# The second tap of C's convolution on ScalarE and GpSimd, and a later load of one weight

**Profile.** How to read it: one execution, slowest core, us unless ns; L and a number is a source line. 1 busy time by engine, 2 the same in 40 slices (tenths; PEclk the granted TensorE clock), 3 DMA queues, 4 the chain that set the end, 5 groups by cost and what they waited for, 6 DMA issues and landing times.

```text
span 1270.5 us, 20796 instructions
## 1 busy us (share of the span) xinstructions
PE 1022.7 (80%) x8076; PEld 613.6 (48%) x8076; DVE 730.2 (57%) x1509; ACT 466.3 (37%) x803; POOL 391.5 (31%) x451
## 2 busy tenths in 40 slices
PE   4798998999899995799986969669734593977895
PEld 2455555555555654464653648446621332533442
DVE  1596898779868885214332233154537656766653
ACT  3445643554464453213110213225415244372210
POOL 1436064534634460202124020650162402202211
PEclk9899999999999997899988989879867786987676
DMA  7201114112102231300001054521020000000000
GB/s 274 73 27 43 40 51 144 35 46 73 36 21 77 74 88 29 135 1 1 0 26 42 0 146 125 182 80 49 26 87 0 1 0 1 17 1 1 17 17 17
DMA packets 52528, 66.69 MB, mean 52 GB/s; under 512 B 16976, under 2 KB 38096, under 8 KB 51792
## 3 DMA queue, kind: packets, MB, share of 16 engines
q1 hardware_dynamic: 48928, 55.40, 13.9%
q0 software_dynamic: 3504, 9.97, 2.7%
HBM read 49.22 MB, written 15.60 MB: 51 GB/s over the span
## 4 chain that ended last, share of the span: by engine, by line
PE 43%; issue 19%; DVE 17%; POOL 10%; DMA 4%; SPq 3%; ACT 3%; POOLq 0%; DVEq 0%; ACTq 0%
PE bank L395 28%; PE dots_mem L395 6%; DVE area L927 4%; DVE stats L935 2%; POOL wide L1316 2%; DVE rowB L927 2%; SPq L1392 2%; POOL X L1332 2%; POOL sorted_rows L1303 2%; PE bank L604 2%; POOL area L1322 1%; PE dots_mem L477 1%; PE bank L483 1%; DMA quad_mem<-sorted_rows 1%; PE bank L495 1%
## 5 line engine op out<-in xcount | busy, mean ns | idle before, releaser
L395 PE MATMUL bank<-hT,w_in 128*128 128x512 f32 x576 | 269.1, 613 | 8.3 <-DVE rowB L927 7.4
L927 DVE SCALAR_TENSOR_TENSOR area<-bank,params,area 128x511 f32<-128x511 f32 (+2 forms) x225 | 164.9, 740 | 31.7 <-ACT area L702 31.5
L395 PEld LDWEIGHTS bank<-hT,w_in 128*128 128x128 f32 x576 | 107.7, 196 | 124.8 <-issue 112.0
L927 DVE SCALAR_TENSOR_TENSOR rowB<-bank,params,rowB 128x511 f32<-128x511 f32 (+2 forms) x192 | 142.2, 741 | 39.3 <-ACT rowB L702 39.0
L1253 POOL TENSOR_TENSOR area<-area,consts 128x512 f32<-128x512 f32 x64 | 82.6, 1290 | 178.7 <-DMA area<-cum_rows 178.4
L1243 POOL TENSOR_SCALAR stats<-stats 128x4 f32<-128x4 f32 x40 | 8.2, 204 | 356.9 <-DVE stats L939 315.1
L702 ACT ACTIVATE rowB<-bank,params 128x512 f32<-128x512 f32 x64 | 49.6, 776 | 100.1 <-PE bank L395 100.1
L702 ACT ACTIVATE area<-bank,params 128x512 f32<-128x512 f32 x75 | 58.2, 777 | 71.3 <-PE bank L395 71.3
L1322 POOL TENSOR_TENSOR area<-area 128x512 f32<-128x512 f32 x16 | 25.1, 1595 | 152.6 <-DVE area L1192 152.6
L1258 POOL TENSOR_TENSOR area<-area,smalls 128x512 f32<-128x512 f32 x64 | 68.8, 1074 | 5.0
L395 PE MATMUL bank<-y_mem,area 128*128 128x256 f32 x128 | 36.3, 453 | 39.7 <-POOL area L1322 39.7
(11 more groups left out here) (248 smaller groups left out, 1876.7 us busy)
## 6 DMA issues: line engine op xcount, KB each, us to landing
area<-cum_rows SPq DMA_DIRECT2D x128, 128.0 KB, 3.1
quad_mem<-sorted_rows SPq DMA_DIRECT2D x22, 256.0 KB, 3.3
expert_rows<-quad_mem SPq DMA_DIRECT2D x22, 256.0 KB, 2.1
w_in<-in_w_in SPq DMA_DIRECT2D x9, 512.0 KB, 7.5
sorted_rows<-quad_mem SPq DMA_DIRECT2D x1, 2944.0 KB, 11.7
X<-in_x SPq DMA_DIRECT2D x4, 512.0 KB, 10.5
quad_mem<-cum_rows SPq DMA_DIRECT2D x16, 128.0 KB, 3.4
y_mem<-quad_mem SPq DMA_DIRECT2D x128, 16.0 KB, 1.9
```

The costliest lines, as they stand in the source:

```text
L395: ins = e.matmul(psum[:, cols], lhsT, rhs, start=(i == 0), stop=(i == len(pairs) - 1))
L927: ins = e.scalar_tensor_tensor(out=dst[:, s:SEQ], in0=banks[b][:, 0:SEQ - s], scalar=w(TAPS - 1 - s), in1=dst[:, s:SEQ], op0=ALU.mult, op1 ...
```

**Starting point.**

- median of 3 runs: 1272.47 us (1270.32 to 1273.17)
- the profiled execution: 1272.3 us, span 1270.5 us
- mean granted TensorE clock: 0.886
- busy TensorE, VectorE, ScalarE, GpSimd: 1022.7, 730.2, 466.3, 391.5 us

**Computes.**

```python
def causal_conv1d(x, w, b):
    K = w.shape[1]      # 4 taps
    y = lax.conv_general_dilated(x, transpose(w)[:, None, :], (1,), padding=[(K - 1, 0)],
                                 feature_group_count=x.shape[-1], ...)
    return y + b

zxbcdt = u @ in_proj_w.T
xBC = causal_conv1d(zxbcdt[..., D_INNER:D_INNER + CONV_DIM], conv_w, conv_b)
x, Bm, Cm = ...                                   # 32 heads, 64 states each for Bm and Cm
cb = einsum('bcihn,bcjhn->bcijh', Cr, Br)         # dot products of C and B within a chunk
scores = where(mask, seg * cb, 0.0)
y_intra = einsum('bcijh,bcjhp->bcihp', scores, xr)
S = einsum('bcqh,bcqhn,bcqhp->bchnp', decay_to_end, Br, xr)   # states, then a scan over chunks
y_inter = einsum('bcqh,bcqhn,bchnp->bcqhp', exp(cum), Cr, Hprev)
```

**Change tried.** For C the second tap is no longer one operation of VectorE: ScalarE writes the product of the bank and the tap's weight to a buffer of its own (`second`, two of them, in the memory of the feed-forward's last weight `w_down`), and GpSimd adds that to `rowC`. VectorE's order in a pair becomes B1, B2, C2, B3, C3. `w_down` is loaded after the last pair, as its memory is in use until then.

```diff
+        second = [down_mem[:, i * SEQ:(i + 1) * SEQ] for i in range(2)]
...
# scalar, proj
+                        if name == "C" and u >= 2:
+                            e.wait_ge(second_added, u - 1)
                         conv_start(("proj" + name, u), (rowB[u % 2] if name == "B" else rowC[u % 8])[:, :],
                                    param("conv_w", ct * TAPS + TAPS - 1), param("conv_b", ct))
+                    psum, _ = wait_written(e, "projC", u)
+                    e.activation(second[u % 2][:, 0:SEQ - 1], psum[:, 0:SEQ - 1], ACT.Copy,
+                                 scale=param("conv_w", ct * TAPS + TAPS - 2)).then_inc(second_done, 1)
...
# vector, proj
-                    conv_taps(CONV[piece], [(("projB", u), rowB[u % 2],
-                                             lambda s: param("conv_w", (KD + m) * TAPS + s)),
-                                            (("projC", u), rowC[u % 8],
-                                             lambda s: param("conv_w", (KD + PAIRS + m) * TAPS + s))])
+                    def tap(name, dst, ct, s):
+                        b = use[name, u][0]
+                        return e.scalar_tensor_tensor(
+                            out=dst[:, s:SEQ], in0=banks[b][:, 0:SEQ - s], scalar=param("conv_w", ct * TAPS + TAPS - 1 - s),
+                            in1=dst[:, s:SEQ], op0=ALU.mult, op1=ALU.add)
+
+                    B, C = ("projB", rowB[u % 2], KD + m), ("projC", rowC[u % 8], KD + PAIRS + m)
+                    e.wait_ge(conv_begun, 2 * CONV[piece] + 1)
+                    tap(*B, 1).then_inc(tap_B, 1)
+                    e.wait_ge(tap_B, 2 * u + 1)
+                    tap(*B, 2).then_inc(tap_B, 1)
+                    e.wait_ge(second_added, u + 1)
+                    tap(*C, 2).then_inc(tap_C, 1)
+                    e.wait_ge(tap_B, 2 * u + 2)
+                    tap(*B, 3).then_inc(read[use["projB", u][0]], 1)
+                    e.wait_ge(tap_C, u + 1)
+                    tap(*C, 3).then_inc(read[use["projC", u][0]], 1)
...
# gpsimd
+                elif kind == "proj":
+                    u = g
+                    e.wait_ge(second_done, u + 1)
+                    e.wait_ge(conv_begun, 2 * CONV[piece] + 2)
+                    row = rowC[u % 8][:, 1:SEQ]
+                    e.tensor_tensor(row, row, second[u % 2][:, 0:SEQ - 1], ALU.add).then_inc(second_added, 1)
...
# sync
-            e.dma_start(w_down, dram["w_down"]).then_inc(load["w_down"], 16)
...
                 elif piece == ("join", LAST):
 
                     wait_written(e, "projC", N_SEQ * PAIRS - 1)
+                    e.wait_ge(second_added, N_SEQ * PAIRS)
+                    e.dma_start(w_down, dram["w_down"]).then_inc(load["w_down"], 16)
```

More of the change, by code:

```diff
@@ L330, in build @@
         rows_picked = [sem(f"rows_picked{t}") for t in range(TILES)]
-        (var_done, root_half, root_done, squared, xn_done, norm_done, neg_a_exp, neg_a_done, conv_begun, conv_tap,
+        (second_done, second_added, tap_B, tap_C, var_done, root_half, root_done, squared, xn_done, norm_done, neg_a_exp, neg_a_done, conv_begun, conv_tap,
          soft_done, a_step, a_done, x_copied, decays_done, edec_done, totals_done, cleared, quad_done, masked, exp_done,
@@ L337, in build @@
          decays1, drives1, scan1, readout1, y1, comb1, blocks_done) = (sem(n) for n in (
-             "var_done root_half root_done squared xn_done norm_done neg_a_exp neg_a_done conv_begun conv_tap "
+             "second_done second_added tap_B tap_C var_done root_half root_done squared xn_done norm_done neg_a_exp neg_a_done conv_begun conv_tap "
              "soft_done a_step a_done x_copied decays_done edec_done totals_done cleared quad_done masked exp_done "
@@ L915, in vector @@
         def vector(e):
-            steps = [0]
+            steps, tapped = [0], [0]
             def conv_taps(number, rows):
@@ L924, in conv_taps @@
                         else:
-                            e.wait_ge(conv_tap, 4 * number + 2 * (s - 2) + i + 1)
+                            e.wait_ge(conv_tap, (TAPS - 2) * tapped[0] + (s - 2) * len(rows) + i + 1)
                         b = use[key][0]
@@ L930, in conv_taps @@
                         ins.then_inc(conv_tap if s < TAPS - 1 else read[b], 1)
+                tapped[0] += len(rows)
             def mean_var(piece, sources):
```

**Effect.** Slower: a run takes 6.2% more time than it did.

| | before | after |
|---|---|---|
| median | 1271.39 us (1270.03 to 1273.17) | 1352.79 us (1348.37 to 1353.16) |
| ratio | | 1.0625, 95% interval 1.0601 to 1.065 |
| span of the profiled execution | 1270.5 us | 1351.2 us |
| busy TensorE, VectorE, ScalarE, GpSimd | 1022.7, 730.2, 466.3, 391.5 us | 1043.7, 699.2, 503.9, 470.0 us |

A forecast was written before the change was run, and what follows sets the result against it. TensorE was taken as the busiest engine, VectorE second. +35 us for late transposes, less 7 us of VectorE waits and about 3 us falling into idle time, gave +25 us: 1297 us, range 1280 to 1310 us.

The forecast's parts named there:

- GpSimd's addition stays off the path: In C's chain, GpSimd's addition (1.3 us) ends near 303.0, C's last tap near 305.1, before dot products at 305.84: still fits.
- ScalarE's product delays the copy of the states behind it, and with it TensorE's transposes, by 0.55 us per pair: On ScalarE, a 0.67 us product before the copy against 0.14 us of slack; transposes some 0.55 us late, 35 us over 64 pairs.
- Taking a tap off VectorE returns about 7 us of TensorE's waits for it: Between 80 and 470 us, removing a 0.74 us tap per pair returns little more than TensorE's 7.4 us of waits for VectorE.
- TensorE's lost time is only its waiting: On TensorE, the sum held only waits: +35 us, less 7 us for VectorE and about 3 us falling into idle time.
- The later load of the last gated weight costs nothing: The weight is needed tens of us after the load's new place, so the later load adds nothing.
- The forecast's rival: VectorE's backlog is the hidden limit; 0.2 us per pair come back net, near 1260 us; faster by over 0.2% got 0.12.

**Why the prediction was wrong.**

The direction was right, the size was a third: 1297 us was forecast, within 1280 to 1310 us, and 1352.79 us was measured. The step that failed is the one on GpSimd's addition: it was taken to start as soon as ScalarE's product is there and to end before anything needs it, so that it costs nothing.

**GpSimd's addition stays off the path: wrong, and this is the main cause of the outcome.** With the addition moved to VectorE, and B's last tap one place forward with it, the kernel took 1300.93 us, 51.9 us less than the changed one's 1352.79 us. In 49 of the 64 pairs the addition did start within 0.64 us of the product's end, in the steady step 0.07 us behind it. In the other 15 it started 1.0 to 9.4 us late, 64.8 us in all. GpSimd runs its operations in the order of its list, and ahead of the addition stand masks, a quad's products (2.7 us), and the waits that come with them: for transfers of decays (up to 8.6 us) and for the root of a norm (up to 6.2 us). All of these now delay C's taps. Just before the dot products of pair 25 the product was ready at 252.44 us and the addition started at 256.91, and VectorE, with B's last tap queued behind the same wait, idled 5.45 us.

The forecast took its times from a step in which GpSimd wasn't free. In the kernel before, it was busy from 293.73 to 305.91 us with no gap over 0.1 us, with masks and a quad's products for pairs to come; at about 301.6 us, when the product would have been ready, the quad's products were under way:

```profile
300.84 0.63 POOL L1278 TENSOR_TENSOR quad_mem<-y_mem,smalls 128x256 f32<-128x256 f32 x1
...
304.85 1.06 POOL L1258 TENSOR_TENSOR area<-area,smalls 128x512 f32<-128x512 f32 x1
```

That alone did no harm, because GpSimd did this work early: it was up to two pairs ahead, and near the end of each of the first three sequences it waited 32.6 to 34.8 us for transfers. The addition ties it to the pair in progress. Where GpSimd was not ahead, the trace of the kernel before shows the loss in advance. At pair 25 GpSimd had waited 8.72 us for what the root of the next norm needs, C's activation started at 218.07 us, and the quad's products that stand ahead of the addition ended at 224.05 us:

```profile
217.59 0.20 POOL L1243 TENSOR_SCALAR stats<-stats 128x4 f32<-128x4 f32 x1 [8.72 <-ACT junk L717]
...
218.07 0.77 ACT L702 ACTIVATE area<-bank,params 128x512 f32<-128x512 f32 x1
...
223.59 0.46 POOL L1280 COPY quad_mem<-totals 128x256 f32<-128x256 f32 x1
```

With the product ready 1.34 us after the activation's start, as in the changed kernel, an addition there would start 4.6 us late by estimate; 4.5 us was measured.

That most of the loss is the order and not the engine was shown by moving masks and quads behind the next pair's addition: with the quads ahead of the masks the kernel took 1310.73 us, 42 us less than the changed kernel, all work on the same engines, and the addition was over 1 us late in 5 pairs in place of 15. The 10 us between this and the addition on VectorE aren't explained. The Trainium skill, PSUM — Partial Sum Buffer, section Engine vs sequencer instructions, says "ScalarE/VectorE/GpSimdE queues are strict FIFO"; the trace agrees, with the 4.5 us between product and addition as its number.

**ScalarE's product delays the copy of the states behind it, and with it TensorE's transposes, by 0.55 us per pair: right, but not in every pair.** Measured are 0.44 us of wait and 0.51 us per step in the steady steps. 39 of 63 steps are longer by 0.42 to 0.58 us, 19.8 us in all, where 35 us were forecast for 64 pairs, less 3 us for delays that fall into idle time. With the product placed behind the copy, those steps fell back from 5.73 to 5.22 us, and the kernel took 1337.47 us; with the addition on VectorE as well, the same move took it from 1300.93 to 1282.28 us. This cause is worth 15 to 19 us.

**Taking a tap off VectorE returns about 7 us of TensorE's waits for it: wrong.** They rose from 7.4 to 20.2 us, and 16.6 us of waits for VectorE's product with the dot products came anew. VectorE's busy time fell by 31 us, but its third tap of B and its later work stand behind a wait for two other engines. With product and addition both moved off the path, VectorE was back to six operations a pair and TensorE's wait for its taps was at 8.0 us.

**TensorE's lost time is only its waiting: incomplete.** Over the mixer it idles 60 us more, and the same matmuls also take 21 us more, at a mean granted clock of 0.94 against 0.98. After three idle gaps of 1.3 to 2.1 us within nine us, eight records of the projections took 6.58 us at a granted clock of 0.56. In the same step of the kernel before they took 3.70 us at a granted clock of 1.00 (2.4 GHz), and the double of that would be 1.2 GHz. On average a microsecond of added waiting came with a third of a microsecond more of this (21 / 60), and the forecast had no term for it. With the addition on VectorE it was 7 us more beside 22 us of added waiting.

**The later load of the last gated weight costs nothing: no run speaks against it.** Alone in the kernel before it took 1274.92 us against 1272.12 us, a ratio of 1.0014 (0.9996 to 1.0031).

The forecast's rival was that VectorE's backlog was the hidden limit, so that relieving it would bring the time to 1260 us. As the change relieves it, it brought nothing: the shortest of the 39 ordinary steps took 5.22 us in the kernel before and no less in any run, with five operations of VectorE per pair or with six. Every run that took a tap off VectorE also made it wait for GpSimd, so what a tap less would bring without that wait isn't shown. Open stays too what makes up the last 12 us (1282.28 against 1270.62 us) when product and addition are both out of the way.

**What to carry to other kernels.**

When work goes to a less busy engine, ask not how long the operation takes there, but what stands ahead of it in that engine's list, what those pieces wait for, and whether the engine does them early now. An engine that works ahead of the others loses that freedom with the first operation that ties it to the work in progress. Look at the irregular steps (here those that also hold a norm, an output projection or a quad), not at the steady one alone: 15 steps of 63 held 57 of 81 us. And place a new operation behind, not ahead of, whatever short copy the busiest engine waits for: that was worth 15 to 19 us for one moved operation.

**What the runs showed of the hardware.**

VectorE's addition of two operands in SBUF had no fixed price. Over its 64 executions, in the kernel with the addition on VectorE:

```profile
L1028 DVE TENSOR_TENSOR area<-area,down_mem x64: 681/692/1623, 44.4 to 517.0; 128x511 f32<-128x511 f32 x64
```

Minimum and median are 681 and 692 ns, the longest 1623 ns, and the mean 914 ns, more than the 746 ns of the tap that it replaced; the taps, which read one operand from PSUM, kept means of 737 to 749 ns. In 33 of the 64 no operation of GpSimd ran at the same time, and all 33 took 681 to 693 ns. Beside the other 31 one ran, and these took 1153 ns on average. GpSimd's operation was longer too, as in the kernel in which ScalarE's product also stands behind the copy of the states:

```profile
300.89 1.06 DVE L1035 TENSOR_TENSOR area<-area,down_mem 128x511 f32<-128x511 f32 x1
...
301.48 1.39 POOL L1289 TENSOR_TENSOR area<-area,smalls 128x512 f32<-128x512 f32 x1
...
307.30 0.85 DVE L1035 TENSOR_TENSOR area<-area,down_mem 128x511 f32<-128x511 f32 x1 [0.89 <-ACT down_mem L708]
307.56 1.08 POOL L1309 TENSOR_TENSOR quad_mem<-y_mem,smalls 128x256 f32<-128x256 f32 x1
```

GpSimd's 1.39 us is 1.06 us elsewhere, its 1.08 us 0.63 us. The Trainium skill, GPSIMD Engine Reference, section Specifications, names contention between the two engines' shared SBUF interfaces when VectorE has two SBUF inputs; these rows agree, though no run took the overlap away and left all else as it was.
